# Two first bodies in an order of their own, and a product by exp(u + k) turned into a scale on ScalarE

**Profiler page.** How to read it: one execution, slowest core, us unless ns; L and a number is a source line. 1 busy time by engine, 2 the same in 40 slices (tenths; PEclk the granted TensorE clock), 3 DMA queues, 4 the chain that set the end, 5 groups by cost and what they waited for, 6 DMA issues and landing times. The chain is left out here.

```text
span 1102.6 us, 23267 instructions
## 1 busy us (share of the span) xinstructions
PE 978.8 (89%) x6344; PEld 875.6 (79%) x6344; DVE 877.7 (80%) x2255; ACT 560.8 (51%) x1020; POOL 749.0 (68%) x762
## 2 busy tenths in 40 slices
PE   3659899999999999999998978999999999998552
PEld 2547788888888888888887768999999899998331
DVE  6798899999999999999988555777776677676586
ACT  4354475557555755575556523444444444443365
POOL 2353777777777777777776772767766676767488
PEclk9779999999999999999999998999999999999555
DMA  6232442454245424542441465987778968985797
GB/s 198 67 85 85 133 130 97 145 162 129 95 145 161 129 95 143 163 129 95 148 140 59 145 203 164 223 219 120 115 148 178 223 108 222 223 205 82 248 394 286
DMA packets 107893, 171.93 MB, mean 156 GB/s; under 512 B 13869, under 2 KB 75976, under 8 KB 107592
## 3 DMA queue, kind: packets, MB, share of 16 engines
q1 hardware_dynamic: 76120, 119.68, 34.2%
q0 software_dynamic: 26976, 35.93, 18.6%
q10 hardware_dynamic: 4752, 15.80, 3.6%
HBM read 173.53 MB, written 76.08 MB: 226 GB/s over the span
## 5 line engine op out<-in xcount | busy, mean ns | idle before, releaser
L1972 POOL DMA_INDIRECT sum_y<-e_y,e_row_at x142 | 224.7, 1582 | 43.6 <-issue 38.7
L1806 PE MATMUL e_h_ps<-e_z_hi,w_room 128*128 128x256 f32 x1136 | 215.2, 282 | 10.6 <-DMA w_room<-w_split 8.2
L1806 PEld LDWEIGHTS e_h_ps<-e_z_hi,w_room 128*128 128x128 f32 x1136 | 179.8, 189 | 14.3 <-issue 10.0
L1850 ACT ACTIVATE e_act_h<-e_h_ps,w_room 128x256 f32<-128x256 f32 x142 | 67.5, 476 | 190.2 <-PE e_h_ps L1806 145.6
L1806 PE MATMUL e_h_ps<-e_z_lo,w_room 128*128 128x256 f32 x568 | 159.0, 280 | 0.0
L1577 POOL DMA_INDIRECT slots_x<-f_xf,f_at x120 | 129.3, 1077 | 28.8 <-issue 28.6
L1822 PE MATMUL e_y_ps<-w_room,e_h_hi 128*128 128x256 f32 x568 | 117.9, 291 | 1.1 <-DVE e_h_lo L1896 1.1
L1889 DVE SCALAR_TENSOR_TENSOR e_h<-e_h_ps,w_room,e_act_h 128x256 f32<-128x256 f32 x142 | 68.1, 482 | 61.3 <-ACT e_act_h L1850 46.0
L1134 DVE RECIPROCAL f_den<-f_den 128x256 f32<-128x256 f32 (+1 forms) x49 | 109.2, 2234 | 0.5
L1806 PEld LDWEIGHTS e_h_ps<-e_z_lo,w_room 128*128 128x128 f32 x568 | 107.4, 189 | 0.0
L655 PE MATMUL f_h_ps<-f_f_hi,f_w_hi 128*128 128x512 f32 x224 | 92.8, 414 | 5.6 <-DVE f_h_room L1170 3.3
(11 more groups left out here) (299 smaller groups left out, 3020.0 us busy)
## 6 DMA issues: line engine op xcount, KB each, us to landing
w_room<-w_split SPq DMA_DIRECT2D x73, 512.0 KB
w_room<-w_split SPq DMA_DIRECT2D x71, 514.0 KB
w_room<-w_split ACTq DMA_DIRECT2D x69, 512.0 KB
rows_room<-slots_x SPq DMA_DIRECT2D x71, 260.0 KB
f_x_in<-x SPq DMA_DIRECT2D x16, 512.0 KB, 5.2
f_x_res<-x SPq DMA_DIRECT2D x16, 512.0 KB, 4.5
x_dram<-f_x_room SPq DMA_DIRECT2D x16, 512.0 KB, 2.9
c_acc<-sum_y SPq DMA_DIRECT2D x16, 512.0 KB, 7.4
```

The source lines that it names most:

```text
L1806: last = pe.matmul(h_ps[q][:, which, :], w13(p, q, part)[:, which, c, :], z[p % 2][:, c, :], start=(n == 0), stop=(n == 5))
L1850: act.activation(act_h[q][:, :], h_ps[q][:, 0, :], ACT.Silu, bias=bias(p, 0, q)).then_inc(silu_ready, 1)
L1972: pool.indirect_dma_start(out=dst[:, :], out_offset=bass.IndirectOffsetOnAxis(ap=row_at[p][:, j:j + 1], axis=0), in_=y[p][:, j, :], in_off ...
```

**Timings so far.**

- median of 3 runs: 1098.8 us
- the profiled execution's own time: 1104.38 us
- its span in the profile: 1102.6 us
- mean granted TensorE clock: 0.939
- TensorE matmuls busy: 978.8 us (89%)
- VectorE busy: 877.7 us (80%)
- GpSimd busy: 749.0 us (68%)
- ScalarE busy: 560.8 us (51%)

**Task.**

```python
z = layernorm(x); xx = shift(z)                 # a quarter of the channels back, a quarter forward in time
k, v, r = (z * m + xx * (1 - m)) @ W.T          # for each of k, v, r its own m and W
# for every channel, over time t, with w = spatial_decay / T and u = spatial_first / T:
out_t = (a + exp(u + k_t) * v_t) / (b + exp(u + k_t))
a, b = a * exp(w) + exp(k_t) * v_t, b * exp(w) + exp(k_t)
x1 = x + layernorm((sigmoid(r) * out) @ Wo.T)
f = layernorm(x1)
result = x1 + layernorm(best two of 8 experts of f, weighed by a softmax, + shared expert of f)
```

**Patch.** ScalarE's new numerator(s, c) forms num as ekv scaled per channel by eu = exp(u), since exp(u + k) v = exp(u) exp(k) v; VectorE's second product with v goes, and TensorE's next matmuls wait for ekv alone. GpSimd's sum waits for num. Bodies 0 and 1 are no longer calls of the common body: each engine has their steps written out. Sequence 1 is normalised before body 0 and transposed between the two chunks of sequence 0, and x of sequence 2 is loaded earlier. The changes of ScalarE's table for silu and back begin with body 2. The cut diff:

```diff
+            def load_x(n, p):
+                if inside(n, SEQS):
+
+                    wait(sp, xn_ready, n - 1)
+                    sp.dma_start(x_in[p][:, :, :], by_tiles(x[n, :, :])).then_inc(x_loaded[p], 16)
...
+                if isinstance(i, int) and i == 0:
+                    load_x(2, 0)
...
-                n = i + 2
-                if inside(n, SEQS) and not (isinstance(n, int) and n < 2):
-
-                    wait(sp, xn_ready, n - 1)
-                    sp.dma_start(x_in[par][:, :, :], by_tiles(x[n, :, :])).then_inc(x_loaded[par], 16)
+                if not (isinstance(i, int) and i <= 0):
+                    load_x(i + 2, par)
...
-                    wait(pe, v_used, 2 * s + c)
+                    wait(pe, ekv_ready, 2 * s + c)
...
             turn(0)
-            steps(pe, body, 0, *LOOP, LAST)
+            kvr(0, 0, (HERE, REST, SHIFT))
+            turn(1)
+            kvr(0, 1, (HERE, REST, SHIFT))
+            steps(pe, body, 1, *LOOP, LAST)
             finish()
...
+            def numerator(s, c):
+
+                if not inside(s, SEQS):
+                    return
+                act.wait_ge(ekv_ready, 2 * s + c + 1)
+                wait(act, g_ready, 2 * s + c - 1)
+                act.activation(num[c][:, :], ekv[c][:, :], ACT.Copy, scale=eu[:, c:c + 1]).then_inc(num_ready, 1)
...
             def body(i, par):
                 h_high(i - 3, 3)
                 exps(i, 0)
+                numerator(i, 0)
                 high_w(i)
                 gate_exp(i - 2)
                 exps(i, 1)
-                prepare(2 * i, ACT.Silu)
+                prepare(2 * i - 4, ACT.Silu)
                 silu(i - 2, 0)
                 normalise_o(i - 1, 1 - par)
                 g_high(i, 0)
                 read_y(i - 3, 0)
+                numerator(i, 1)
                 silu(i - 2, 1)
...
+            normalise_x(1, 1)
             act.wait_ge(consts_in, 16 * CONSTS)
             act.wait_ge(u_ready, 1)
-            steps(act, body, 0, *LOOP, LAST)
+            act.activation(eu[:, :], u[:, :], ACT.Exp).then_inc(eu_ready, 1)
+            act.wait_ge(eu_ready, 1)
+            exps(0, 0)
+            numerator(0, 0)
+            high_w(0)
+            exps(0, 1)
+            high(1)
+            numerator(0, 1)
+            g_high(0, 0)
+            normalise_x(2, 0)
+            g_high(0, 1)
+            exps(1, 0)
+            numerator(1, 0)
+            high_w(1)
+            normalise_o(0, 0)
+            g_high(1, 0)
+            high(2)
+            exps(1, 1)
+            numerator(1, 1)
+            normalise_x1(0, 0)
+            f_high(0, 0, 0)
+            f_high(0, 0, 1)
+            g_high(1, 1)
+            steps(act, body, 2, *LOOP, LAST)
             finish()
...
+                wait(dve, num_ready, 2 * s + c - 1)
                 dve.tensor_tensor(ekv[c][:, :], ek[c][:, :], v_ps[:, :], ALU.mult).then_inc(ekv_ready, 1)
-                dve.tensor_tensor(num[c][:, :], eku[c][:, :], v_ps[:, :], ALU.mult).then_inc(v_used, 1)
                 wait(dve, bd_ready, 2 * s + c - 1)
...
+            moments_x(1, 1)
+            aggregate(LN_X, 1, 1)
...
-            steps(dve, body, 0, *LOOP, LAST)
+            scans(0, 0)
+            denominator(0, 0)
+            invert(0, 0, slice(0, T // 2))
+            invert(0, 0, slice(T // 2, T))
+            low(1)
+            scans(0, 1)
+            gate(0, 0, 2)
+            moments_x(2, 0)
+            aggregate(LN_X, 2, 0)
+            denominator(0, 1)
+            invert(0, 1, slice(0, T))
+            gate(0, 1, 3)
+            low_w(0)
+            scans(1, 0)
+            moments_o(0, 0)
+            aggregate(LN_O, 0, 0)
+            denominator(1, 0)
+            invert(1, 0, slice(0, T // 2))
+            invert(1, 0, slice(T // 2, T))
+            gate(1, 0, 2)
+            moments_x1(0, 0)
+            aggregate(LN_X1, 0, 0)
+            low(2)
+            scans(1, 1)
+            low_w(1)
+            denominator(1, 1)
+            invert(1, 1, slice(0, T))
+            gate(1, 1, 3)
+            steps(dve, body, 2, *LOOP, LAST)
             finish()
...
+                pool.wait_ge(num_ready, 2 * s + c + 1)
                 pool.tensor_tensor(num[c][:, :], num[c][:, :], a_sum[c][:, 0:T], ALU.add)
...
+            inverse_std(LN_X, 1, 1)
...
-            steps(pool, body, 0, *LOOP, LAST)
+            running_sums(0, 0)
+            running_sums(0, 1)
+            g_low(0, 0)
+            inverse_std(LN_X, 2, 0)
+            g_low(0, 1)
+            running_sums(1, 0)
+            inverse_std(LN_O, 0, 0)
+            add_x(0, 0)
+            g_low(1, 0)
+            inverse_std(LN_X1, 0, 0)
+            running_sums(1, 1)
+            g_low(1, 1)
+            steps(pool, body, 2, *LOOP, LAST)
             finish()
...
```

More of the change, by code:

```diff
@@ L199, in first_pass @@
         u = sb("u", [P, CC])
+        eu = sb("eu", [P, CC])
         scale_c = sb("scale_c", [P, 3, SUBS])
@@ L317, in first_pass @@
         ekv_ready = sem("ekv_ready")
-        v_used = sem("v_used")
+        eu_ready = sem("eu_ready")
+        num_ready = sem("num_ready")
         scans_ready = sem("scans_ready")
@@ L696, in late_route @@
                 pe.wait_ge(flo_ready, 2 * s + 2)
-                pe.wait_ge(v_used, 2 * SEQS)
+                pe.wait_ge(ekv_ready, 2 * SEQS)
                 if s == LAST:
@@ L954, in body @@
                 silu(i - 2, 3)
-                prepare(2 * i + 1, ACT.Exp)
+                prepare(2 * i - 3, ACT.Exp)
                 f_high(i - 1, 1 - par, 0)
@@ L993, in finish @@
                 exps(LAST, 0)
+                numerator(LAST, 0)
                 high_w(LAST)
@@ L996, in finish @@
                 exps(LAST, 1)
-                prepare(2 * LAST, ACT.Silu)
+                numerator(LAST, 1)
+                prepare(2 * LAST - 4, ACT.Silu)
                 normalise_o(SECOND, 0)
@@ L1011, in finish @@
                 silu(THIRD, 3)
-                prepare(2 * LAST + 1, ACT.Exp)
+                prepare(2 * LAST - 3, ACT.Exp)
                 h_high(THIRD, 3)
@@ L1015, in finish @@
                 normalise_o(LAST, 1)
-                prepare(2 * LAST + 2, ACT.Silu)
+                prepare(2 * LAST - 2, ACT.Silu)
                 read_y(THIRD, 0)
@@ L1027, in finish @@
                 late_h_high(SECOND, 2)
-                prepare(2 * LAST + 3, ACT.Exp)
+                prepare(2 * LAST - 1, ACT.Exp)
                 late_h_high(SECOND, 3)
                 gate_exp(LAST)
-                prepare(2 * LAST + 4, ACT.Silu)
+                prepare(2 * LAST, ACT.Silu)
                 late_silu(LAST, 0)
```

**Forecast.** TensorE was taken to bound the first pass from about 90 us and to starve for normalised rows before. 1098.8 us less 8 for the earlier first product of sequence 2 and 1 for the scale: about 1090 us, range 1081 to 1096.

**Effect.** The edit hardly moved the run time (-0.4%).

The changed kernel takes 1094.5 us (median of 22 runs, 1088.99 to 1100.95) where the kernel before takes 1099.1 us (22 runs, 1095.78 to 1101.46). The ratio is 0.996, with a 95% interval from 0.9947 to 0.9974: 4.6 us faster, about half of the forecast.

What follows compares the result with a forecast made beforehand.

Steps and rivals of the forecast that it cites:

- TensorE starves before 90 us: First pass before about 90 us: TensorE's transposes waited 25.3 us for normalised rows, 13.3 us of it for sequences 1 and 2.
- z_lo of sequence 1 at 40.5, of sequence 2 at 69: First two bodies: z_lo of sequence 1 ends near 40.5 instead of 47.5 us, of sequence 2 at 69 instead of 78.5.
- VectorE would owe 9 us, so sequence 2's first product comes near 82: 8 us: Before sequence 2's first product VectorE owes some 9 us where it owed 4; product near 82 instead of 90.14: 8 us.
- 8 us, which the TensorE-bound loop keeps.: Loop after sequence 2's first product: bound by TensorE from about 90 us, so it keeps the 8 us gained there.
- 1 us for the scale: All bodies: taking a 0.68 us product from VectorE twice a body and giving ScalarE as much gains 1 us in all.
- ScalarE standing at the scale, to 1104 us: 14 bodies: ScalarE waits for VectorE's product, about 1 us each, ending near 1104 us; slower by over 0.3% given 0.06.

**Why the prediction was right in its direction and twice too large.**

**The main cause.** The change brings sequence 2's z_lo (the low part of its transposed rows) forward by 9.0 us, and 3.5 us of that are left when sequence 3's z_lo starts, one body later. These are from the second pair of traces, of both kernels without the loads at a change of expert; the first pair, of the whole kernels, has 10.7 and 6.1 us. In between, TensorE waits in body 2 for VectorE, which still owes the second half of sequence 1: its g comes at 78.13 us, so the output projection of sequence 1 stands 3.4 us on TensorE for g_lo (2.9 us in the second pair), a wait that the kernel before does not have. When that half's reciprocal was cut from 512 to 32 columns (3.0 us of VectorE), the wait went, the changed kernel was 4.4 us faster (1078.9 to 1074.6 us, both without the loads at a change of expert) and its last z_lo 4.6 us sooner, while the kernel before with the same cut did not get faster (1081.6 to 1082.2 us). With the cut in both, the change gained 8.2 us at the first product of sequence 2, and 7.7 us of that were left at the last z_lo. So VectorE's debt holds up body 2 after the change and did not before it.

**TensorE starves before 90 us.** Right as to the rows: its wait for them over the first 110 us fell from 25.3 to 12.4 us, of which 11.9 belong to sequence 0. But it then waited 9.9 us for VectorE's products with v and 7.2 us for g_lo, which it did not before, so that its waits in this stretch fell from 39.8 to 37.3 us only.

**z_lo of sequence 1 at 40.5, of sequence 2 at 69.** These were the forecast ends of the split of the transposed rows; right in kind, and better than said: they end at 37.8 and 67.8 us. TensorE, which no longer stood between the two halves of sequence 0, had a granted clock of 1.00 from 27 to 30 us where two executions of the kernel before had 0.50 and 0.51, and the last matmul of the second half's projection starts at 33.5 us where it started at 36.2 in the trace that the forecast was read from.

**VectorE would owe 9 us, so sequence 2's first product comes near 82: 8 us.** This is VectorE's first product with v for sequence 2. The place was right (81.36 and 82.34 us in two executions). The gain was read against one trace, where the step stood at 90.14; in a second execution of the same first pass it stood at 88.13. TensorE ran its matmuls at 1.2 GHz until later in the first: 12 matmuls against 18 in 81 to 84 us, after the same 4.46 us of idle time. So 8 us was nearer 6 in the second pair.

**"8 us, which the TensorE-bound loop keeps."** This is the step that failed. The sum stopped at the first product of sequence 2 and took body 2 for bound by TensorE. But its output projection needs the g that VectorE owes, and routing comes behind the projection: of 5.8 us at the first product of sequence 2, 4.6 are left at its second product and 3.5 at z_lo of sequence 3 (8.8, 6.0 and 6.1 us in the first pair). In the second pair the last 1.1 us went with TensorE's clock, which was lower there in the changed kernel (0.50 over 105 to 111 us, against 0.64 and 0.79 over 111 to 117 us in the kernel before). From z_lo of sequence 3 on the loop does keep what is left: 3.4 us at sequence 4 and 3.8 at the last one.

**1 us for the scale.** This was the forecast for moving VectorE's second product with v to ScalarE as a scale. In the loop nothing speaks against that size: from z_lo of sequence 4 to the last it takes 403.3 to 404.2 us with the scale (four traces) and 403.7 to 405.1 us without (four). What the prediction missed is where else it counts. The scale put alone into the kernel before changed nothing that could be measured (ratio 1.0007, 0.999 to 1.0025), nor did the new order with VectorE's product kept (1.0002, 0.9981 to 1.0023), while both together gave 0.996. In the traces the order alone reaches z_lo of sequence 3 at 114.06 us and with the scale at 111.2 us: the order makes VectorE the limit of body 2, and the scale takes a product of 0.68 us off that chain in each chunk. That reading of the two halves rests on one trace each; their times alone do not settle it, since the two intervals reach down to 0.998 and 0.999.

**ScalarE standing at the scale, to 1104 us.** The rival was that ScalarE, which works in order, would lose about 1 us a body waiting at the scale for VectorE's product. It did not come: ScalarE waited for VectorE's product 2.9 us, in 8 waits, over 310 us of the loop, and the scale alone did not make the kernel before slower by more than its interval shows (up to 1.0025).

**What was tried and fell.** That the experts gave the gain back, since their last scatter came only 5.4 us sooner where the first came 9.5 us sooner. With the loads at a change of expert left out of both kernels, the experts took 325.8 and 326.0 us, and the change was worth 2.7 us, not the 8 to 9.5 us that this would give. The 8.2 us between the two traced executions are more than the 4.6 us between the medians because the traced execution of the kernel before took 1104.38 us, against its median of 1099.1.

**Why a cut of 3.0 us gave 4.4.** At z_lo of sequence 3 it gave 4.9 us: 2.9 by the wait for g_lo that went, and 2.0 in a stretch in which TensorE's clock differed. Behind a wait of 2.8 us for the shared expert's product, the same in both traces, TensorE ran at 1.2 GHz without the cut and stayed at 2.4 GHz with it, and from there to z_lo of sequence 3 it took 5.7 and 3.7 us. In all eight traces of these kernels and their variants that stretch follows a wait of 2.8 to 3.1 us; it took 3.7 us in the two that kept 2.4 GHz and 4.4 to 5.7 us in the six whose clock fell.

**What stays open.** Why the clock fell in six and not in two, and so whether the 2.0 us belong to VectorE's debt or to chance: the two are the kernels with the short reciprocal, the changed one and the one before, and each has one trace. The Trainium skill says of TensorE's clock, in "TensorE: Matmul & The Clock Gate", Part 1, that "the default state is throttled, and activity releases the throttle", and that the point of change differs from run to run. The traces agree in that the lower level stands behind idle stretches of TensorE (4.46 us before body 2), and that it ended later in one execution than in another after the same idle time. It does not stand behind every one: after the 2.9 us for g_lo in the changed kernel without the loads at a change of expert the granted clock was 1.00 from 81 to 87 us.

**What to carry to other kernels.**

When a step is moved forward, follow every engine's debt at the new moment, not only the first step that the bottleneck takes up next: here TensorE got its rows 9 us sooner and then stood for the half that VectorE had not finished. Two parts of a change may be worth nothing alone and something together, when the one makes the engine the limit that the other relieves; the traces here read so, while the times leave it open. Before a gain is read as the difference of two traces, hold each traced execution's own time against the timed runs: one of these two was 5 us off its median.

**What the runs showed of the hardware that was not expected.**

Two executions of the same first pass were 3.6 us apart when z_lo of sequence 4 started (155.4 and 151.8 us), and TensorE's granted clock tells them apart: 1.2 GHz in the one and 2.4 GHz in the other over 81 to 84 us. Behind one and the same wait, of 2.8 to 3.1 us, the clock fell to 1.2 GHz in six traces and stayed at 2.4 GHz in two, and the 3.7 us of work behind it became 4.4 to 5.7. Leaving out a part of a kernel (here the loads at a change of expert) went with a narrower spread of the runs: 22 runs of the changed kernel lie within 12.0 us, 5 runs of its cut form within 2.6 us; 5 runs are few to tell a spread from.
